# Opening of a retention and expert kernel: chunk 0 of x loaded and normalised by itself, weights in four blocks, gate function called first

## The diff under test

Chunk 0 of x comes in one transfer of its own, ahead of all else, and chunk 1 in another behind the first two weight blocks. The weights come in four blocks (512, 512, 1024, 1024 columns) instead of three of 1024, and are rounded and subtracted by block. Chunk 0 has statistics of its own and is normalised by VectorE instead of ScalarE; chunk 1 has its own statistics too, behind the third weight block in VectorE's list. A small Silu stands first in ScalarE's list. The gate's matmuls wait for half of their weights at a time. The copy of `C_BASE` with its wait moves from before the first rotation to before the first step.

```diff
+W_PARTS = (slice(0, 512), slice(512, 1024), slice(1024, 2048), slice(2048, 3072))
...
             x_rows = x_in.rearrange("b (n p) d -> p b n d", p=P)
-            for b in range(B):
-                sp.dma_start(x_all[:, b, 0:2, :], x_rows[:, b, 0:2, :]).then_inc(x_in_sem[0], 16)
-            sp.dma_start(cst[:, C_ID], const_in[:, C_ID]).then_inc(id_in, 16)
-            for i in range(3):
-                sp.dma_start(w_raw[:, 1024 * i:1024 * i + 1024], wqkvg_in[:, 1024 * i:1024 * i + 1024]).then_inc(w_in[i], 16)
+            sp.dma_start(x_all[:, :, 0, :], x_rows[:, :, 0, :]).then_inc(x_in_sem[0], 16)
+            for i, s in enumerate(W_PARTS):
+                sp.dma_start(w_raw[:, s], wqkvg_in[:, s]).then_inc(w_in[i], 16)
+                if i == 0:
+                    sp.dma_start(cst[:, C_ID], const_in[:, C_ID]).then_inc(id_in, 16)
+                elif i == 1:
+                    sp.dma_start(x_all[:, :, 1, :], x_rows[:, :, 1, :]).then_inc(x_in_sem[1], 16)
...
-            rstd_x(0, slice(0, 2 * B))
+            rstd_x(0, slice(0, B))
+            rstd_x(1, slice(B, 2 * B))
             for i in range(4):
                 rotate(0, i)
-            rstd_x(1, slice(2 * B, NT))
+            rstd_x(2, slice(2 * B, NT))
...
             def normalise_x(n):
-                if isinstance(n, int) and n == 0:
-                    act.wait_ge(x_nb, 1)
-                else:
-                    act.wait_ge(xT_mm, n)
+                act.wait_ge(xT_mm, n)
+                if isinstance(n, int) and n == 1:
+                    act.wait_ge(x_nb, 2)
...
-            for i in range(3):
+            act.wait_ge(pool_init, 2)
+            act.activation(b1_cur[:, 0, :], half_row[:, 0:FC], ACT.Silu)
+            for i, s in enumerate(W_PARTS):
                 act.wait_ge(w_in[i], 16)
-                act.activation(w_hi[:, 1024 * i:1024 * i + 1024], w_raw[:, 1024 * i:1024 * i + 1024], ACT.Copy).then_inc(w_hi_done, 1)
-                if i == 0:
-                    normalise_x(0)
-                elif i == 1:
+                act.activation(w_hi[:, s], w_raw[:, s], ACT.Copy).then_inc(w_hi_done, 1)
+                if i == 1:
                     x_high(0)
             normalise_x(1)
             open_gate(0, False)
...
-                    if not (isinstance(n, int) and n == 0):
+                    if isinstance(n, int) and n == 0:
+                        pe.wait_ge(w_lo_done, j // 2 + 1)
+                    else:
                         pe.wait_ge(rot_mul, 4 * n + j + 1)
...
             x_turn(0)
-            pe.wait_ge(w_lo_done, 1)
             project_g(0, False)
-            pe.wait_ge(w_lo_done, 2)
+            pe.wait_ge(w_lo_done, 3)
             project_qk(0, sg_done, [1, 2, 3, 4])
-            pe.wait_ge(w_lo_done, 3)
+            pe.wait_ge(w_lo_done, 4)
             project_v(0, False, False)
...
+            def normalise_first():
+
+                eng.wait_ge(x_nb, 1)
+                for b in range(B):
+                    ins = eng.tensor_scalar(xn[:, b, :], x_all[:, b, 0, :], rs_x[:, b:b + 1], nb_x[:, b:b + 1], ALU.mult, ALU.add)
+                ins.then_inc(xn_done, 1)
+
             eng.memset(eps_x, EPS)
             link(eng.memset(route[:, :], 0.0))
-            x_stats(0, 0, 2)
-            for i in range(3):
+            x_stats(0, 0, 1)
+            for i, s in enumerate(W_PARTS):
                 eng.wait_ge(w_hi_done, i + 1)
-                s = slice(1024 * i, 1024 * i + 1024)
                 eng.tensor_tensor(w_lo[:, s], w_raw[:, s], w_hi[:, s].bitcast(F32), ALU.subtract).then_inc(w_lo_done, 1)
                 if i == 0:
+                    normalise_first()
+                elif i == 1:
                     x_low(0)
+                elif i == 2:
+                    x_stats(1, 1, 2)
             eng.wait_ge(c_in[0], 48)
+            for i in range(4):
+                rotate(0, i)
+            x_stats(2, 2, NC)
+            x_low(1)
             eng.wait_ge(c_in[1], 16)
             eng.tensor_copy(before[:, 1, :], cst[:, C_BASE])
-            for i in range(4):
-                rotate(0, i)
-            x_stats(1, 2, NC)
-            x_low(1)
             eng.wait_ge(k_in[0], 32)
             step(0, False, False, True)
```

More of the change, by code:

```diff
@@ L197, in rotated_at @@
             return rot_k[:, odd, i // 2, :] if i % 2 else rot_q[:, i // 2, :]
-        x_in_sem = [sem(f"x_in_sem{i}") for i in range(2)]
+        x_in_sem = [sem(f"x_in_sem{i}") for i in range(3)]
         id_in = sem("id_in")
@@ L203, in preln_retention_moe_kernel @@
         c_in = [sem(f"c_in{i}") for i in range(2)]
-        w_in = [sem(f"w_in{i}") for i in range(3)]
+        w_in = [sem(f"w_in{i}") for i in range(len(W_PARTS))]
         small_in = sem("small_in")
@@ L270, in _ @@
             for b in range(B):
-                sp.dma_start(x_all[:, b, 2:NC, :], x_rows[:, b, 2:NC, :]).then_inc(x_in_sem[1], 16)
+                sp.dma_start(x_all[:, b, 2:NC, :], x_rows[:, b, 2:NC, :]).then_inc(x_in_sem[2], 16)
             sp.dma_start(cst[:, C_MASK.start:C_ALL], const_in[:, C_MASK.start:C_ALL]).then_inc(c_in[1], 16)
@@ L551, in _ @@
             copy_qk(0)
-            act.wait_ge(x_nb, 2)
+            act.wait_ge(x_nb, 3)
             act.wait_ge(small_in, 64)
@@ L1068, in x_stats @@
             def x_stats(i, n0, n1):
-                eng.wait_ge(x_in_sem[i], 16 * B)
+                eng.wait_ge(x_in_sem[i], [16, 16, 16 * B][i])
                 for n in range(n0, n1):
```

## The computation

```python
xn = layernorm(x)
q, k, v, g = (xn @ W.T for W in (Wq, Wk, Wv, Wg))    # 512, 512, 1024, 1024 columns
q, k = rotary(q), rotary(k)
scores = q @ k.T * D ** -0.5 * decay                 # causal, 8 heads
o = layernorm_per_head(scores @ v) * gn_weight + gn_bias
x = x + (o * silu(g)) @ Wo.T
t = layernorm(x)
e = argmax(t @ centroids.T)                          # one expert for each token
x = x + t + relu(ln_e(t) @ W1[e] + b1[e]) @ W2[e] + b2[e]
```

## Where the time went without the edit

| what | value |
|---|---|
| median of 3 runs | 304.92 us (304.17 to 304.97) |
| profiled execution, its own time | 304.09 us |
| span of the profiled execution | 302.3 us |
| busy: TensorE matmul, VectorE, GpSimd, ScalarE | 267.8, 225.0, 172.9, 165.0 us |
| first gate matmul of chunk 0 on TensorE | 10.11 us after the start |
| load of the gate's function table on ScalarE | at 11.24 us, 1.28 us |
| chain that ended last, share of the span | PE 68%, issue 10%, POOL 9%, DVE 4%, ACT 3%, DMA 3% |

### Profiler output for the unedited kernel

One profiled execution on the slowest core, in us unless ns is written; L12 is line 12 of the kernel. 1 busy time (PEld: TensorE's weight loads), 2 busy tenths in 40 slices (PEclk: granted clock), 3 DMA queues, 4 the chain that ended last, 5 costly groups with the idle time before them and its releaser, 6 DMA issues.

```text
span 302.3 us, 7293 instructions
## 1 busy us (share of the span) xinstructions
PE 267.8 (89%) x2349; PEld 248.2 (82%) x2349; DVE 225.0 (74%) x781; ACT 165.0 (55%) x384; POOL 172.9 (57%) x199
## 2 busy tenths in 40 slices
PE   0799969999999999999999999999869409999990
PEld 0668958998998999889999989999869309999990
DVE  2599935968878696887869687877386727999990
ACT  3942595267449735944773495367364034666640
POOL 3065623953896298369729845972768521555552
PEclk9999998999999999999999999999996857999998
DMA  7999999999810000000000000010000124234300
GB/s 217 352 408 388 416 409 387 384 385 386 278 39 2 0 2 36 2 0 18 18 0 0 36 0 0 4 38 0 2 18 18 37 72 111 87 91 115 106 22 0
DMA packets 19212, 36.90 MB, mean 122 GB/s; under 512 B 2273, under 2 KB 8548, under 8 KB 18800
## 3 DMA queue, kind: packets, MB, share of 16 engines
q1 hardware_dynamic: 17680, 33.33, 31.3%
q0 software_dynamic: 1504, 3.22, 2.9%
HBM read 15.08 MB, written 21.92 MB: 122 GB/s over the span
## 4 chain that ended last, share of the span: by engine, by line
PE 68%; issue 10%; POOL 9%; DVE 4%; ACT 3%; DMA 3%; SPq 1%; POOLq 0%; DVEq 0%
PE bankU L714 10%; PE bankA L695 8%; POOL out L439 7%; PE bankU L650 6%; PE bankU L709 5%; PE bankA L675 3%; PE bankB L675 2%; PE bankB L723 2%; PE bankA L588 2%; PE bankC L588 2%; PE bankA L590 2%; PE bankA L589 2%; PE bankC L723 2%; PE bankC L589 2%; PE bankC L590 2%
## 5 line engine op out<-in xcount | busy, mean ns | idle before, releaser
L334 POOL TENSOR_TENSOR yT<-yT,sg 128x512 f32<-128x512 f32 x29 | 36.7, 1289 | 45.8 <-ACT yT L484 45.8
L467 ACT ACTIVATE z<-bankU,small 128x128 f32<-128x128 f32 x124 | 45.5, 485 | 27.0 <-POOL small L323 27.0
L318 POOL TENSOR_TENSOR small<-small,half_row 128x8 f32<-128x8 f32 (+3 forms) x34 | 41.4, 1218 | 25.5 <-DVE small L915 11.4
L439 POOL DMA_INDIRECT out<-sg,w_raw x23 | 22.3, 970 | 31.1 <-DVE sg L1162 30.8
L484 ACT ACTIVATE yT<-bankU,gn 128x256 f32<-128x256 f32 x64 | 30.0, 574 | 15.9 <-PE bankU L650 15.9
L912 DVE BATCH_NORM_STATS2 st_u<-bankU 128x6 f32<-128x128 f32 x128 | 26.9, 283 | 14.4 <-PE bankU L714 14.4
L714 PE MATMUL bankU<-v_sb,prob 128*128 128x128 f32 x256 | 32.6, 281 | 0.0
L714 PEld LDWEIGHTS bankU<-v_sb,prob 128*128 128x128 f32 x256 | 29.9, 192 | 1.8
L570 ACT ACTIVATE qkT<-w 128x512 f32 x23 | 14.5, 629 | 25.8 <-PE bankU L837 15.2
L1150 DVE TENSOR_SCALAR sg<-bankU,b_cur 128x128 f32<-128x128 f32 x92 | 25.9, 344 | 2.6 <-PE bankU L837 1.8
L328 POOL TENSOR_TENSOR rot_q<-rot_q,rot_sin 128x512 f32<-128x512 f32 x16 | 20.5, 1282 | 11.9 <-DVE rot_sin L906 11.9
(11 more groups left out here) (210 smaller groups left out, 729.5 us busy)
## 6 DMA issues: line engine op xcount, KB each, us to landing
bucket<-fill SPq DMA_DIRECT2D x8, 2112.0 KB, 21.0
w<-in_w SPq DMA_DIRECT2D x2, 2048.0 KB, 21.4
w_raw<-bucket SPq DMA_DIRECT2D x23, 132.0 KB, 2.1
w_raw<-in_wqkvg SPq DMA_DIRECT2D x3, 512.0 KB, 5.0
cst<-in_constants SPq DMA_DIRECT2D x1, 1536.0 KB, 9.5
bucket<-fill SPq DMA_DIRECT2D x1, 924.0 KB, 21.0
x_all<-in_x SPq DMA_DIRECT2D x2, 384.0 KB, 7.8
cst<-in_constants SPq DMA_DIRECT2D x1, 768.0 KB, 6.3
```

Source lines behind the costliest of these rows:

```text
L318: return pool.tensor_tensor(out_ap, in_ap, half_row[:, 0:in_ap.shape[1]], ALU.pow)
L334: pool.tensor_tensor(y, y, sg[:, ds(n % 2, 1), 2 * j:2 * j + 2, :].rearrange("p a h n -> p (a h n)"), ALU.mult).then_inc(y_done, 1)
L439: pool.indirect_dma_start(out=out.rearrange("b t d -> (b t) d"), in_=eout[:, k % RING, :], in_offset=None, out_offset=bass.IndirectOffsetO ...
L467: a = act.activation(z[:, b, h * V:(h + 1) * V], bankU[b][h % 2][:, (h // 2) * V:(h // 2 + 1) * V], ACT.Identity, scale=rs_u[:, b, h:h + 1 ...
```

## Timing with the edit

The kernel now needs 1.1% more time.

The changed kernel takes 308.17 us (median; 307.08 to 309.27), the kernel before 304.95 us beside it: slower by 1.1%, ratio 1.011, 95% interval 1.0086 to 1.0135. The profiled execution took 307.38 us with a span of 305.2 us, 2.9 us longer than before.

The account below looks back on a forecast made before the run. It took a chain across engines, not one busy engine, to bound the first 15 us. Of two microseconds won, 0.7 reach the query projection (13.9 instead of 14.60) and shift everything behind: 304.2 us, range 303.0 to 305.3.

Parts of the forecast that it names:

- the start of the chain: Opening, ScalarE: rounding the third weight block starts once the high part of x is there, at about 7.5 us.
- GpSimd's power: Opening, chunk 1's statistics: GpSimd's power and the product together take 1.0 us before ScalarE normalises.
- The gate's matmuls move forward: Opening, TensorE: first gate matmul near 8.1 us instead of 10.1, the gate's end near 12.7.
- Chunk 1 now has its own statistics, and ScalarE must normalise it before it opens the gate: Opening: this chain sums to about 13.8 us; query projection near 13.9 instead of 14.60, TensorE waiting about 1.2.
- The other terms: Opening, same chain: rounding weights 1.06 us, subtracting 1.2, statistics 1.5, normalising 0.87, gate activation 0.6.
- Everything behind shifts by that: After the opening: all later work moves earlier by the 0.7 us that reach the query projection.
- the strongest way to a slower end: Projections: the new wait lowers TensorE's clock, twelve matmuls take 0.4 us instead of 0.23, about 306.3 us; slower 0.11.

## Afterwards

### Why the prediction was wrong

The prediction foresaw 304.2 us, with no change as the likeliest outcome and a chance of 0.11 for a slower kernel; the kernel became 1.1% slower, 308.17 us. It had the mechanism and mis-sized it: it let the queries and keys start 0.7 us earlier than before, and they started 2.30 us later, for two terms of its sum were too short, the start of the chain and GpSimd's power.

The main cause is the order of work in ScalarE's list: with the normalising of chunk 1 moved behind the gate activations, and nothing else altered, the kernel took 304.5 us, ratio 0.9994 (0.9977 to 1.0011) to the kernel before. In the change that normalising waits for statistics that VectorE takes only behind the third weight block, so the gate's banks fill up and are not emptied: ScalarE idles 3.43 us in front of that normalising, and TensorE 2.65 us for its first free bank. With the statistics moved ahead of that block instead, the time is 304.5 us too. Cut at either of these two links, the chain costs nothing against the kernel before; that is shown. What the late landing of the third block costs by itself is read from the timeline: no run made that block alone land earlier.

- "The gate's matmuls move forward": right, but mis-sized. They start at 8.77 us (estimate 8.1, before 10.11). Their end was put at 12.7 and came at 14.25, as they ran at the slow pace throughout; but TensorE waited 2.65 us for ScalarE behind it (1.2 foreseen), so that cost nothing.
- "Chunk 1 now has its own statistics, and ScalarE must normalise it before it opens the gate": right. The chain was named, link by link; its sum failed. It foresaw the projection of queries and keys at 13.9 us; it came at 16.90.
- The term that failed most is the chain's start. The sum let ScalarE round the third block as soon as it had the high part of x, at 7.5 us. The rounding began at 9.63, after a wait of 1.71 us for the transfer: 2.1 of the 3.0 us by which the projection came later than foreseen. The prediction had a landing time for the first block only (4.7; the rounding began at 4.15) and none for the third.
- The power and product were put at 1.0 us and took 1.98 from GpSimd's start to the normalising. The power of the same two columns per partition took 0.72 us at 4.59, but 1.60 at 13.42, where a subtraction of 1.22 us, with two operands in SBUF, had started 0.17 us ahead of it on VectorE. With the statistics taken earlier VectorE ran nothing beside it, and it took 0.70. The Trainium skill, "SBUF — State Buffer", section "Who interferes with whom", says that such a VectorE operation and a GpSimd operation that reads SBUF share a port, and that the one that comes second waits for the first. The trace agrees for GpSimd as the second: 13.25 + 1.22 = 14.47, and the power ended 0.55 us behind that. Not so the other way round: the subtraction that began at 4.82, 0.23 us after the first power and while that ran, took 0.69 us, as the next one at 7.68 did with GpSimd idle.
- The other terms held: rounding 1.06, subtracting 1.22, statistics 1.48 (1.5), normalising 0.88 (0.87). The errors of the two that failed, 2.1 and 1.0 us, make up the 3.0 us within 0.1.
- "Everything behind shifts by that": at first it did, the other way than foreseen. The 2.30 us of the projection became 2.90 by the first normalising of heads, of which 2.45 were there at VectorE's first rotation. The rest is put down to the clock, below. Later it was no plain shift: the lag was 1.56 us at the first output projection, 1.95 at chunk 6, 1.44 at the first expert tile and 2.92 at the end. Three of these steps, from 2.90 to 1.56, from 1.95 to 1.44 and from 1.44 to 2.92, go with a stretch at the lower clock that one kernel has and the other lacks; this is a coincidence in time, read from one profile of each, and no run tested it. The kernel before was granted 0.53 from 44.6 to 48.0 us and 0.66 from 225 to 235, the changed one 1.00 at 47.5 to 51.0 and at 225 to 235; from 253 to 257, in the expert layer, it was 1.00 before and 0.50 in the changed kernel. The step from 1.56 to 1.95 does not: both were granted 1.00 from 61 to 88 us.
- As the strongest way to a slower end the prediction named TensorE's clock, which the new wait would lower, at 306.3 us. The clock did fall behind the new wait, but it cost little. Windows of the changed kernel (stretch, us, busy times of PE, PEld, DVE, ACT and POOL, granted clock, DMA share, GB/s):

```profile
14.30:16.90 2.60, 0.00 (x0) 0.03 (x1) 0.17 (x1) 1.50 (x4) 0.92 (x2) 1.00 1.10 336
16.90:18.50 1.60, 1.60 (x7) 1.27 (x8) 0.55 (x1) 1.32 (x3) 0.00 (x0) 0.92 1.02 351
18.50:21.90 3.40, 3.40 (x10) 2.71 (x9) 3.40 (x7) 0.00 (x0) 2.58 (x3) 0.54 1.07 404
```

TensorE did no matmul for 2.6 us, and from 18.5 to 21.9 it was granted 0.54, mostly the level of 1.2 GHz, with matmuls of 512 columns 0.43 us apart instead of 0.23. But VectorE's rotations are the chain there and went on without a pause (17.95 to 22.7). Only the value projection slid: the next chunk's transpose lags by 2.88 us (24.12 against 21.24) where the rotations lag by 2.45, so I estimate the clock's part there at some 0.4 us.

Were the slower transfers to blame? Not alone. With the transfers of the kernel before and ScalarE's order as changed, the kernel still took 307.63 us (1.006 to 1.0125): there the third block waited for ScalarE, not the other way round, and the projection started 0.28 us earlier than in the changed kernel. With the gate opened first, the kernel took 304.5 us with the new transfers and 305.56 with the old. Why they moved fewer bytes per second at 5 to 9 us is open: smaller blocks and the other order were not tried apart.

### What to carry to other kernels

When a change cuts one early transfer or statistic in two, follow the second half: it gets a place in every in-order queue that it passes, and whoever stands behind it there inherits all its waits. Put work that is needed late (here chunk 1, transposed only at 24 us in the changed kernel) behind work that frees a resource (here the gate's banks), and give each transfer in a chain's sum a landing time of its own.

### What the hardware showed that was not expected

- A lead in the opening did not reach the end. With the gate first the query projection starts 1.90 us earlier than before, the first rotation 1.43 and the first expert tile 1.66, but the span ends only 0.34 us earlier: the expert layer took 54.90 instead of 53.58 us, its first part at the lower clock for longer. The kernel with chunk 1's statistics taken earlier shows the same: 54.8 us, granted 0.84 from 253 to 257 where the gate-first kernel was granted 0.85 and the kernel before 1.00. This was read from one profiled execution of each kernel, not tested.
- The granted clock reads 1.00 from 10.0 to 13.4 us of the kernel before, yet its matmuls of 256 columns follow each other every 0.21 us, and every 0.12 from 13.8 on. Here the spacing told the pace, not the row. In the changed kernel the gate's matmuls kept 0.21 to the last, at 13.84; with only ScalarE's order changed they reached 0.12 at 12.0. The Trainium skill, "TensorE: Matmul & The Clock Gate", Part 1, calls the slow state the default, which these first matmuls bear out.
- From the first to the second output projection the changed kernel and the one with the gate first both take 0.33 us longer than before (27.36 and 27.37 against 27.03 us). In both, VectorE's last rotation of that step starts 20.48 us behind the first output projection instead of 20.13, and TensorE waits 0.23 us for it; why the rotation is late is open.
